# Routed experts in half-size slots, two slots of different experts per unit, and row order that makes long runs in memory

## The chip, the cores and the metric

One core of one Trainium2 chip runs the whole program as one launch. The metric is device time in microseconds, the median of several runs. The profile is that of one execution.

## The reference

Input is x of 32 graphs with 256 nodes and 128 features, and one weighted adjacency matrix per graph. Four residual stages follow, each on a layer norm of x: a graph network (gnn0), a feed-forward stage whose two layers add one of 16 routed experts per half graph (ffn0), graph attention with 8 heads (gnn1), and the stage that this case is about:

```python
shared = gelu(x @ W1s + b1s) @ W2s + b2s
rw = softmax(x @ Wr)                    # 8 experts
topw, topi = top_k(rw, 2)
topw = topw / sum(topw)
mask = sum(one_hot(topi, 8) * topw)
h = gelu(einsum('bsd,edf->bsef', x, W1p) + b1p)      # 128 -> 512
priv = einsum('bsef,efd->bsed', h, W2p) + b2p        # 512 -> 128
return shared + einsum('bsed,bse->bsd', priv, mask)
```

All is fp32. There are 8192 nodes (tokens), so 16384 pairs of a token and a chosen expert. Only the chosen experts are computed.

## The kernel before, in words

x stays in on-chip memory as `X`, 128 partitions by 64 tiles of 128 features; token number is tile x 128 + partition. Each stage is a block in which every engine runs its own loop (`sweep`): iteration i of an engine's body does the parts of units i, i-1, i-2 and so on that are its own (`at(k)` is unit i-k), and engines wait for one another by counting semaphores. The first iterations are written out, the middle ones are a hardware loop of two iterations per turn with a branch at L62.

Setup loads x in eight chunks of 8 tiles on the SP queue (L1702, L1709), every piece of 512 bytes, one row of one token, since neighbouring rows lie in different partitions. gnn0 then loads each graph's adjacency (`a_AT`, L205) and one routed weight (`WC` from `WrT`, L207) on the same queue; GpSimd adds the self loop (L270) before the first matmul.

`route` computes the shared expert, picks two experts per token, counts the place of each row in its expert's region, and GpSimd scatters rows of 129 words (128 features, and the number of the output row in the last) to `rows_in` in device memory by indirect DMA (L1199). At its end VectorE turns the counts into a table with one entry per slot: the expert (`slot_e`) and the first row (`slot_row`). A slot is 256 consecutive rows of one expert's region; 16384 / 256 + 8 = 72 slots are always enough, and all 72 are run. Each region's end is padded with one slot of zero rows (`padding`, made by a memset at L1183).

`experts` runs over the slots. SP loads slot s (L1510, first row read into a register). In iteration i:

- TensorE transposes slot i-1 (into `p_x`), multiplies slot i-4 by its W2 (L1593, eight matmuls) and slot i-2 by its W1 (L1601, four matmuls with 256 columns). Each fp32 matmul leaves two records.
- VectorE takes slot i-5: copies the row numbers to `to2` (L1522), reads the expert number (L1500), adds the bias b2 to the product (`y`, L1525). Then slot i-1: reads the expert number, copies the expert's W1 to `W1_here` (L1529), copies the transposed rows to `xT` (L1531); then it moves the row numbers on, `to1` (L1535) and `to0` (L1539).
- ScalarE applies Gelu with the expert's bias to slot i-3, four times 256 columns (L1571), after one read of the expert number.
- GpSimd scatters slot i-5 to `rows_out`, 128 rows per indirect DMA (L1553).

Reading the expert number is `value_load`, an instruction of the engine's own queue that brings a number from on-chip memory into a register, followed by register arithmetic and a range check; the register then gives the address in `W1`, `b1`, `W2` or `b2`.

`combine` runs over 8 units of 1024 tokens with two buffers: SP loads the two experts' rows of a unit (L1644, two DMAs of 512 KB), ScalarE and VectorE weight and add them (L1670, L1655, L1660), and ScalarE's queue stores the unit (L1674).

Of the kernel before, what the change touches and what calls it, by code (L numbers as in the profile page):

```python
# [93 lines left out]
def one(ap):  # L94
    return ap.rearrange("p a d -> p (a d)")
# [947 lines left out]
def route(nc, outer, X, ident, mhalf, lneps, weights, slot_e, slot_row, rows_in, route_weights, weights_in, expert_weights, expert_weights_in, d):  # L1043


    with ExitStack() as ctx:
# [86 lines left out]
        def pad(eng, experts):  # L1133

            eng.wait_ge(table, 3)
            for e in experts:
                r = eng.value_load(last[0:1, e:e + 1], min_val=0, max_val=ROWS - SLOT)
                eng.dma_start(rows_in[bass.ds(r, SLOT), :].rearrange("(t p) d -> p t d", p=P),
                              padding[:, e * TILES:(e + 1) * TILES, :]).then_inc(padded, 16)
            eng.wait_ge(padded, 16 * EXPERTS)  # L1140

        with nc.Block() as block:
            @block.sync
            def _(sp):

                W1e, b1e, W2e, b2e = expert_weights
                sp.dma_start(W1e[:, :, :], d["e_W1"].rearrange("e p f -> p e f")).then_inc(expert_weights_in, 16)
                sp.dma_start(W2e[:, :, :].rearrange("p e (f n) -> p (e f) n", n=D), d["e_W2"].rearrange("e (f p) n -> p (e f) n", p=P)).then_inc(expert_weights_in, 16)
                sp.dma_start(b1e[:, :, :], d["e_b1T"]).then_inc(expert_weights_in, 16)
                sp.dma_start(b2e[:, :, :], d["e_b2x2"].partition_broadcast(P)).then_inc(expert_weights_in, 16)  # L1150

                sp.wait_ge(consts, 11)
                sp.wait_ge(table, 1)
                for k in range(SPARE_TILES):
                    r = EXPERTS * REGION + k * P
                    sp.dma_start(rows_in[r:r + P, :], padding[:, EXPERTS * TILES + k, :]).then_inc(spare_rows, 16)
                sp.wait_ge(spare_rows, 16 * SPARE_TILES)
                pad(sp, range(0, EXPERTS, 2))

            @block.gpsimd  # L1160
            def _(pool):
# [16 lines left out]
                for k in range(CHOICES):  # L1178
                    made(pool.iota(target[:, :, :, k * TILES:(k + 1) * TILES], [[NODES, GRAPHS], [P, TILES]], base=k * TOKENS, channel_multiplier=1))
# [275 lines left out]
def experts(nc, outer, ident, slot_e, slot_row, rows_in, rows_out, expert_weights, weights_in):  # L1455

    with ExitStack() as ctx:
# [15 lines left out]
        W1_here = two("e_W1_here", [P, FF])  # L1473
# [25 lines left out]
        def expert(eng, s):  # L1499
            return eng.value_load(one(slot_e[0:1, bass.ds(pair(s), 1), par(s):par(s) + 1]), min_val=0, max_val=EXPERTS - 1)  # L1500

        with nc.Block() as block:
            @block.sync
            def _(sp):
                def body(at):
                    if s := at(0):
                        sp.wait_ge(kept, count(s, 1, back=2))
                        sp.wait_ge(x_turned, count(s, 1, back=2))
                        r = sp.value_load(one(slot_row[0:1, bass.ds(pair(s), 1), par(s):par(s) + 1]), min_val=0, max_val=ROWS - SLOT)
                        sp.dma_start(xg[par(s)][:, :, :], rows_in[bass.ds(r, SLOT), :].rearrange("(t p) d -> p t d", p=P)).then_inc(rows_here[par(s)], 16)  # L1510

                sweep(sp, 0, body, SLOTS)

            @block.vector
            def _(dve):
                dve.wait_ge(weights_in, 64)

                def body(at):
                    if s := at(5):
                        dve.wait_ge(scattered[par(s)], 16 * TILES * pair(s))  # L1520
                        dve.wait_ge(moved, count(s, 1))
                        dve.tensor_copy(to2[par(s)][:, :], to1[par(s)][:, :]).then_inc(aimed, 1)  # L1522
                        e = expert(dve, s)
                        dve.wait_ge(product, count(s, 1))
# [11 lines left out]
                    if s := at(1):  # L1536
                        dve.wait_ge(rows_here[par(s)], loads(s))
# [3 lines left out]
                sweep(dve, 5, body, SLOTS)  # L1541

            @block.gpsimd
            def _(pool):
                def body(at):
                    if s := at(5):
                        pool.wait_ge(aimed, count(s, 1))
                        pool.wait_ge(result, count(s, 1))
# [7 lines left out]
                sweep(pool, 5, body, SLOTS)  # L1556
                for b in range(2):
                    pool.wait_ge(scattered[b], 16 * TILES * (SLOTS // 2))

            @block.scalar  # L1560
            def _(act):
                act.wait_ge(weights_in, 64)

                def body(at):
                    if s := at(3):
                        e = expert(act, s)
                        act.wait_ge(product, count(s, 1, back=2))
                        for f in range(4):
                            if f % 2 == 0:
                                act.wait_ge(hidden, count(s, 2, f // 2 + 1))  # L1570
# [3 lines left out]
                sweep(act, 3, body, SLOTS)  # L1574

            @block.tensor
            def _(pe):
                pe.wait_ge(weights_in, 64)

                def body(at):  # L1580
                    if s := at(1):
                        pe.wait_ge(rows_here[par(s)], loads(s))
# [13 lines left out]
                    if s := at(2):  # L1596
                        pe.wait_ge(x_sb, count(s, 1))
                        pe.wait_ge(W1_ready, count(s, 1))
                        pe.wait_ge(gelu, count(s, 4, back=2))
                        for f in range(4):  # L1600
                            mm = nc.tensor.matmul(p_h[par(s)][f // 2][:, (f % 2) * NODES:(f % 2 + 1) * NODES], W1_here[par(s)][:, f * P:(f + 1) * P],  # L1601
                                                  xT[par(s)][:, :], start=True, stop=True)
                            if f % 2:
                                mm.then_inc(hidden, 1)

                sweep(pe, 4, body, SLOTS)
# [6 lines left out]
def combine(nc, outer, X, weights, rows_out, out):  # L1613

    with ExitStack() as ctx:
# [12 lines left out]
        yt = rows_out[0:CHOICES * TOKENS, :].rearrange("(k j v t p) d -> k j v p t d", k=CHOICES, v=2, t=UNIT, p=P)  # L1628
        ot = out.rearrange("g n d -> (g n) d").rearrange("(j v t p) d -> j v p t d", v=2, t=UNIT, p=P)
# [51 lines left out]
def setup(nc, outer, X, x_rest_in, gnn0_weights, gnn0_weights_in, ident, mhalf, lneps, rmseps, epsi, WC, WS, biases, ids, d):  # L1681

    with ExitStack() as ctx:
# [13 lines left out]
        with nc.Block() as block:  # L1697
            @block.sync
            def _(sp):
                xt = d["x"].rearrange("g (t p) d -> p (g t) d", p=P)  # L1700
# [58 lines left out]
def program(nc, d, out):  # L1759
    with ExitStack() as outer:  # L1760
# [29 lines left out]
        slot_e = sb("slot_e", [1, SLOTS // 2, 2], I32)  # L1790
        slot_row = sb("slot_row", [1, SLOTS // 2, 2], I32)
# [49 lines left out]
```

## Time and profile before

| what | us |
|---|---|
| median of 3 runs | 1547.66 (1546.37 to 1553.25) |
| the profiled execution | 1551.69 |
| its span, first to last instruction | 1549.5 |
| expert stage, from 1214 to 1498 | 284 |
| combine stage, from 1498 to the end | 51.5 |

TensorE is busy for 1361.3 us of the span (88%), VectorE for 1106.7 (71%), ScalarE for 1010.1 (65%), GpSimd for 557.1 (36%). Such a share is a mean over stages that differ; busy time does not hold what an engine's queue does by itself, such as register reads, branches and the issuing of DMAs. In the rows below an engine's name with a q is its queue. "Idle before" is time in which the engine did no work, with what ended it; "issue" there means that nothing the profile shows was waited for.

### The profile page before, as it was taken

To read this page: it belongs to the slowest core of one execution; us is meant where nothing else is said; L and a number is where in the kernel's file an instruction comes from. 1 tells how busy PE (TensorE), PEld (TensorE's weight loads), DVE (VectorE), ACT (ScalarE), POOL (GpSimd) and SP (SyncE) were. 2 spreads that over 40 slices of the span, in tenths; PEclk is the share of its full clock that TensorE was granted. 3 is DMA by queue.
4 is the path that set the end of the run, shared out by engine and by line. 5 is a ranking of instruction groups with operands and counts; after the bars stand their busy time and mean duration, and the time that the engine had idled before them with its cause. 6 is when DMAs were issued, how large, how long until landed. Compare 5 with 4: busy or idle time off the path is not lost. (4 is left out here: it accounts for less than half of the span.)

```text
span 1549.5 us, 40252 instructions
## 1 busy us (share of the span) xinstructions
PE 1361.3 (88%) x9480; PEld 1167.9 (75%) x9481; DVE 1106.7 (71%) x4475; ACT 1010.1 (65%) x2903; POOL 557.1 (36%) x869
## 2 busy tenths in 40 slices
PE   2999979999759999999999999969998599999940
PEld 1677769999728887778777788868888499999940
DVE  2999965666479998989898999767777344444435
ACT  0666646666459999999999999835454244444433
POOL 2778731111321121111121100027778355555530
PEclk9999989999869999999999999979999799999985
DMA  8323210000111111010111110043111322222239
GB/s 218 96 94 95 95 32 2 0 0 0 32 42 26 25 33 26 25 26 24 28 36 27 25 25 18 2 143 80 51 50 56 71 71 70 73 69 71 71 88 264
DMA packets 104622, 88.25 MB, mean 57 GB/s; under 512 B 10294, under 2 KB 89014, under 8 KB 104374
## 3 DMA queue, kind: packets, MB, share of 16 engines
q1 hardware_dynamic: 85286, 63.21, 15.1%
q0 software_dynamic: 8704, 17.91, 3.7%
q10 hardware_dynamic: 10512, 5.90, 1.5%
q14 instruction: 90, 0.74, 0.2%
q8 instruction: 30, 0.49, 0.1%
HBM read 56.50 MB, written 24.20 MB: 52 GB/s over the span
## 5 line engine op out<-in xcount | busy, mean ns | idle before, releaser
L890 PE MATMUL c_po<-c_V,c_ET 128*128 128x128 f32 x2048 | 275.2, 277 | 3.9 <-DVE c_z L691 1.3
L795 ACT ACTIVATE c_E<-c_L,c_shift 128x256 f32<-128x256 f32 x512 | 259.5, 517 | 0.0
L890 PEld LDWEIGHTS c_po<-c_V,c_ET 128*128 128x128 f32 x2048 | 248.6, 192 | 12.1 <-DVE c_z L691 6.6
L1571 ACT ACTIVATE e_hT<-e_ph,e_b 128x256 f32<-128x256 f32 x288 | 118.7, 470 | 173.4 <-PE e_ph L1601 172.5
L660 DVE CUSTOM_DVE_ANT_0 c_L<-c_pk,c_mask 128x256 f32<-128x256 f32 x512 | 206.2, 414 | 4.8 <-PE c_pk L848 4.6
L691 DVE SCALAR_TENSOR_TENSOR c_z<-c_po,c_inv,c_z 128x128 f32<-128x128 f32 x448 | 155.3, 347 | 45.9 <-ACT c_E L795 18.2
L667 DVE SCALAR_TENSOR_TENSOR c_L<-c_L 128x512 f32<-128x512 f32 x256 | 170.4, 675 | 2.2 <-PE c_pk L848 1.3
L781 ACT COPY c_ET<-c_pe 128x512 f32<-128x512 f32 x256 | 149.2, 583 | 32.6 <-PE c_pe L104 31.4
L1553 POOL DMA_INDIRECT rows_out<-e_y,e_to x144 | 140.0, 972 | 57.4 <-issue 57.4
L756 POOL TENSOR_TENSOR c_ve<-c_mv,lneps 128x2 f32<-128x2 f32 x32 | 15.9, 498 | 388.6 <-DVE c_mv L717 388.6
L104 PE MATMUL c_pe<-ident,c_E 128*128 128x128 f32 x1024 | 153.6, 273 | 0.0
L1593 PE MATMUL e_py<-e_W,e_hT 128*128 x1152 | 140.6, 275 | 0.5 <-issue 0.4
L1199 POOL DMA_INDIRECT rows_in<-d_pay,d_row x128 | 126.6, 989 | 35.5 <-issue 30.0
L1601 PE MATMUL e_ph<-e_xT,e_W_here 128*128 128x256 f32 x576 | 138.2, 383 | 0.0
L1593 PEld LDWEIGHTS e_py<-e_W,e_hT 128*128 128x128 f32 x1152 | 134.5, 192 | 1.0 <-issue 0.9
L858 PE MATMUL c_pv<-c_values_w,c_fT 128*128 128x512 f32 x256 | 132.2, 598 | 0.1
L848 PE MATMUL c_pk<-c_head_keys,c_queriesT 128*128 128x256 bf16 x512 | 100.6, 280 | 28.1 <-DVE c_top L660 22.1
L104 PEld LDWEIGHTS c_pe<-ident,c_E 128*128 128x128 f32 x1024 | 118.3, 141 | 7.1 <-issue 2.2
L501 PEld LDWEIGHTS b_py<-b_hT,b_W_here 128*128 128x128 f32 x1024 | 120.5, 193 | 3.6 <-issue 2.0
L501 PE MATMUL b_py<-b_hT,b_W_here 128*128 128x128 f32 x1024 | 120.8, 276 | 1.4 <-issue 1.4
L470 ACT ACTIVATE b_hT<-b_py,biases 128x128 f32<-128x128 f32 x256 | 80.0, 363 | 61.0 <-PE b_py L501 48.6
L848 PEld LDWEIGHTS c_pk<-c_head_keys,c_queriesT 128*128 128x128 bf16 x512 | 43.5, 99 | 100.9 <-DVE c_top L660 65.8
(225 smaller groups left out, 2758.2 us busy)
## 6 DMA issues: line engine op xcount, KB each, us to landing
e_xg<-rows_in SPq DMA_DIRECT2D x72, 129.0 KB
a_AT<-in_adjT SPq DMA_DIRECT2D x32, 256.0 KB, 2.7
WC<-in_WrT SPq DMA_DIRECT2D x32, 256.0 KB, 2.8
c_AN<-in_adj SPq DMA_DIRECT2D x32, 256.0 KB, 2.6
f_y<-rows_out SPq DMA_DIRECT2D x16, 512.0 KB, 5.8
X<-in_x SPq DMA_DIRECT2D x8, 512.0 KB, 7.5
out<-X ACTq DMA_DIRECT2D x8, 512.0 KB, 4.7
c_queriesT<-c_qkT SPq DMA_DIRECT2D x32, 96.0 KB
```

Source lines behind the costliest of these rows:

```text
L104: return nc.tensor.transpose(out, in_, ident)
L501: mm = nc.tensor.matmul(p_y[l][:, (2 * k + t) * P:(2 * k + t + 1) * P], W_here[l][par(g)][:, t, m * HID + k * P:m * HID + (k + 1) * P], hT ...
L660: dve.tensor_tensor_reduce(L[par(g)][:, t, h, :], p_k[h % 2][:, t * NODES:(t + 1) * NODES], mask[par(g)][:, t, :], 1.0, -3.4e38, ALU.add, ...
L667: dve.scalar_tensor_tensor(out=e, in0=e, scalar=LEAK, in1=e, op0=ALU.mult, op1=ALU.max).then_inc(leaky, 1)
L691: dve.scalar_tensor_tensor(out=z[par(g)][:, t * D:(t + 1) * D], in0=p_o[i % 2][:, c:c + D], scalar=inv[par(g)][:, n:n + 1], in1=base, op0= ...
L781: act.copy(ET[w % 2][:, :], p_e[w % 2][:, :]).then_inc(e_sb, 1)
L795: act.activation(E[par(g)][:, t, h, :], L[par(g)][:, t, h, :], ACT.Exp, bias=shift[par(g)][:, n:n + 1], accum_out=total[par(g)][:, n:n + 1 ...
L848: mm = nc.tensor.matmul(p_k[h % 2][:, t * NODES:(t + 1) * NODES], queriesT[par(g)][:, h, t * P:(t + 1) * P], head_keys[par(g)][:, h, :], s ...
L890: mm = nc.tensor.matmul(p_o[i % 2][:, c:c + D], ET[w % 2][:, (2 * k + m) * P:(2 * k + m + 1) * P], V[par(g)][:, m, n % HEADS, :], start=(m ...
L1553: pool.indirect_dma_start(out=rows_out, out_offset=bass.IndirectOffsetOnAxis(ap=to2[par(s)][:, t:t + 1], axis=0), in_=y[par(s)][:, t, :], ...
L1593: mm = nc.tensor.matmul(p_y[par(s)][:, t * D:(t + 1) * D], hT[par(s)][:, f, t * P:(t + 1) * P], one(W2[:, bass.ds(e, 1), f * D:(f + 1) * D ...
L1601: mm = nc.tensor.matmul(p_h[par(s)][f // 2][:, (f % 2) * NODES:(f % 2 + 1) * NODES], W1_here[par(s)][:, f * P:(f + 1) * P], xT[par(s)][:, ...
```

## The change

A slot becomes 128 rows. 16384 / 128 + 8 = 136 slots are always enough; two neighbouring slots of the table, whose experts may differ, make one unit of 256 rows, so `experts` runs over 68 units. Every step that depends on the expert is done once per half: SP reads two first rows and issues two loads of 128 rows; VectorE reads the expert number four times, adds the bias in two halves and copies two W1; ScalarE applies Gelu in eight pieces of 128 columns; TensorE reads two expert numbers and does the first layer in eight matmuls of 128 columns. The padding is half as long.

The second part is the order of tokens in memory. The host lays x out as partition, tile, feature, and reorders the output back; `rows_out` gets the same order through the row numbers made by the iota at L1179. A chunk of 8 tiles is then one piece of 4 KB in each partition, when x is loaded, when `rows_out` is read in `combine`, and when the result is stored; the pieces of neighbouring partitions are 32 KB apart. In on-chip memory every token is where it was.

```diff
-SLOT = TILES * P
+SLOT = P
...
-SPARE_TILES = EXPERTS * TILES
+SPARE_TILES = EXPERTS
...
-PAD_TILES = EXPERTS * TILES + SPARE_TILES
+PAD_TILES = EXPERTS + SPARE_TILES
+UNITS_E = SLOTS // TILES
...
-                eng.dma_start(rows_in[bass.ds(r, SLOT), :].rearrange("(t p) d -> p t d", p=P),
-                              padding[:, e * TILES:(e + 1) * TILES, :]).then_inc(padded, 16)
+                eng.dma_start(rows_in[bass.ds(r, SLOT), :], padding[:, e, :]).then_inc(padded, 16)
...
-                    made(pool.iota(target[:, :, :, k * TILES:(k + 1) * TILES], [[NODES, GRAPHS], [P, TILES]], base=k * TOKENS, channel_multiplier=1))
+                    made(pool.iota(target[:, :, :, k * TILES:(k + 1) * TILES], [[TILES, GRAPHS], [1, TILES]], base=k * TOKENS, channel_multiplier=GRAPHS * TILES))
...
-        W1_here = two("e_W1_here", [P, FF])
+        W1_here = two("e_W1_here", [P, TILES, FF])
...
-                        r = sp.value_load(one(slot_row[0:1, bass.ds(pair(s), 1), par(s):par(s) + 1]), min_val=0, max_val=ROWS - SLOT)
-                        sp.dma_start(xg[par(s)][:, :, :], rows_in[bass.ds(r, SLOT), :].rearrange("(t p) d -> p t d", p=P)).then_inc(rows_here[par(s)], 16)
+                        for t in range(TILES):
+                            r = sp.value_load(one(slot_row[0:1, bass.ds(pair(s), 1), par(s) * TILES + t:par(s) * TILES + t + 1]), min_val=0, max_val=ROWS - SLOT)
+                            sp.dma_start(xg[par(s)][:, t, :], rows_in[bass.ds(r, SLOT), :]).then_inc(rows_here[par(s)], 16)
...
-                        e = expert(dve, s)
-                        dve.wait_ge(product, count(s, 1))
-                        dve.tensor_tensor(y[par(s)][:, :, :].rearrange("p t d -> p (t d)"), p_y[par(s)][:, 0:TILES * D], one(b2[:, bass.ds(e, 1), :]), ALU.add).then_inc(result, 1)
+                        for t in range(TILES):
+                            e = expert(dve, s, t)
+                            if t == 0:
+                                dve.wait_ge(product, count(s, 1))
+                            dve.tensor_tensor(y[par(s)][:, t, :], p_y[par(s)][:, t * D:(t + 1) * D], one(b2[:, bass.ds(e, 1), 0:D]), ALU.add).then_inc(result, 1)
...
-                        e = expert(dve, s)
-                        dve.wait_ge(hidden, count(s, 2, back=2))
-                        dve.tensor_copy(W1_here[par(s)][:, :], one(W1[:, bass.ds(e, 1), :])).then_inc(W1_ready, 1)
+                        for t in range(TILES):
+                            e = expert(dve, s, t)
+                            if t == 0:
+                                dve.wait_ge(hidden, count(s, 2, back=2))
+                            dve.tensor_copy(W1_here[par(s)][:, t, :], one(W1[:, bass.ds(e, 1), :])).then_inc(W1_ready, 1)
...
-                        e = expert(act, s)
...
-                        for f in range(4):
-                            if f % 2 == 0:
-                                act.wait_ge(hidden, count(s, 2, f // 2 + 1))
-                            act.activation(hT[par(s)][:, f, :], p_h[par(s)][f // 2][:, (f % 2) * NODES:(f % 2 + 1) * NODES], ACT.Gelu,
-                                           bias=b1[:, bass.ds(e, 1), f]).then_inc(gelu, 1)
...
+                        for t in range(TILES):
+                            e = expert(act, s, t)
+                            act.wait_ge(hidden, count(s, 2, t + 1))
+                            for f in range(4):
+                                act.activation(hT[par(s)][:, f, t * P:(t + 1) * P], p_h[par(s)][t][:, f * P:(f + 1) * P], ACT.Gelu,
+                                               bias=b1[:, bass.ds(e, 1), f]).then_inc(gelu, 1)
...
-                        pe.wait_ge(gelu, count(s, 4))
-                        pe.wait_ge(result, count(s, 1, back=2))
-                        e = expert(pe, s)
-                        for t in range(TILES):
+                        pe.wait_ge(result, count(s, 2, back=2))
+                        for t in range(TILES):
+                            e = expert(pe, s, t)
+                            pe.wait_ge(gelu, count(s, 8, 4 * t + 4))
...
-                        for f in range(4):
-                            mm = nc.tensor.matmul(p_h[par(s)][f // 2][:, (f % 2) * NODES:(f % 2 + 1) * NODES], W1_here[par(s)][:, f * P:(f + 1) * P],
-                                                  xT[par(s)][:, :], start=True, stop=True)
...
+                        for t in range(TILES):
+                            for f in range(4):
+                                mm = nc.tensor.matmul(p_h[par(s)][t][:, f * P:(f + 1) * P], W1_here[par(s)][:, t, f * P:(f + 1) * P],
+                                                      xT[par(s)][:, t * P:(t + 1) * P], start=True, stop=True)
+                            mm.then_inc(hidden, 1)
...
-        yt = rows_out[0:CHOICES * TOKENS, :].rearrange("(k j v t p) d -> k j v p t d", k=CHOICES, v=2, t=UNIT, p=P)
-        ot = out.rearrange("g n d -> (g n) d").rearrange("(j v t p) d -> j v p t d", v=2, t=UNIT, p=P)
+        yt = rows_out[0:CHOICES * TOKENS, :].rearrange("(k p j v t) d -> k j v p t d", k=CHOICES, v=2, t=UNIT, p=P)
+        ot = out.rearrange("p (j v t) d -> j v p t d", v=2, t=UNIT)
...
-        "x": v["x"],
+        "x": c(v["x"].reshape(GRAPHS * TILES, P, D).transpose(1, 0, 2)),
```

## Rows read from the trace of the kernel before

**Rows 1.** Stretches: us; busy TensorE, weight loads, VectorE, ScalarE, GpSimd; clock; DMA.

```profile
1214.00:1498.00 284.00, 272.53 (x1872) 252.38 (x1872) 116.41 (x432) 118.73 (x288) 153.77 (x216) 0.98 0.24 67
1290.00:1350.00 60.00, 60.00 (x421) 55.92 (x420) 26.03 (x97) 26.39 (x64) 34.32 (x49) 1.00 0.25 71
1498.00:1549.50 51.50, 0.00 (x0) 0.00 (x0) 27.04 (x72) 19.57 (x64) 0.00 (x0) 0.50 0.92 245
```

**Rows 2.** Instructions by time, VectorE, expert stage: start, length, what [idle before].

```profile
1341.04 0.43 DVE L1529 COPY e_W_here<-e_W 128x512 f32 x1 [1.30 <-PE e_ph L1601]
1341.38 0.42 DVE L1531 COPY e_xT<-e_px 128x256 f32<-128x256 f32 x1
...
1342.39 0.17 DVE L1522 COPY e_to<-e_to 128x2 int32<-128x2 int32 x1 [0.28 <-issue]
1343.26 0.42 DVE L1525 TENSOR_TENSOR e_y<-e_py,e_b 128x256 f32<-128x256 f32 x1 [0.70 <-PE e_py L1593]
1344.77 0.43 DVE L1529 COPY e_W_here<-e_W 128x512 f32 x1 [1.08 <-PE e_ph L1601]
...
1345.91 0.17 DVE L1522 COPY e_to<-e_to 128x2 int32<-128x2 int32 x1
1346.78 0.42 DVE L1525 TENSOR_TENSOR e_y<-e_py,e_b 128x256 f32<-128x256 f32 x1 [0.70 <-PE e_py L1593]
1348.51 0.43 DVE L1529 COPY e_W_here<-e_W 128x512 f32 x1 [1.30 <-PE e_ph L1601]
```

**Rows 3.** Instructions by time, TensorE, the same stretch.

```profile
1340.95 1.95 PE L1593 MATMUL e_py<-e_W,e_hT 128*128 x16
...
1342.73 1.89 PE L1601 MATMUL e_ph<-e_xT,e_W_here 128*128 128x256 f32 x8
```

**Rows 4.** Instructions by time, combine stage.

```profile
1507.23 1.23 DVE L1660 TENSOR_TENSOR X<-X,f_y 128x1024 f32<-128x1024 f32 x1 [0.29 <-ACT f_y L1670]
...
1515.68 0.40 ACT L1670 ACTIVATE f_y<-f_y,weights 128x128 f32<-128x128 f32 x1 [4.94 <-DMA f_y<-rows_out]
...
1518.26 1.22 DVE L1660 TENSOR_TENSOR X<-X,f_y 128x1024 f32 x1 [0.24 <-ACT f_y L1670]
...
1539.78 1.22 DVE L1660 TENSOR_TENSOR X<-X,f_y 128x1024 f32 x1 [0.35 <-ACT f_y L1670]
```

**Rows 5.** Stretches with heavy transfers, columns as in rows 1.

```profile
11.00:22.00 11.00, 0.00 (x0) 0.00 (x0) 5.49 (x23) 1.28 (x1) 0.92 (x2) 1.00 1.20 293
1022.00:1026.00 4.00, 0.00 (x0) 0.00 (x0) 3.59 (x17) 0.00 (x0) 1.31 (x3) 0.50 1.04 390
1026.00:1032.00 6.00, 4.83 (x15) 3.95 (x16) 4.03 (x28) 2.22 (x5) 0.00 (x0) 0.50 1.06 295
```

**Rows 6.** Instructions by time, VectorE, stage ffn0.

```profile
299.92 0.42 DVE L409 TENSOR_TENSOR b_tmp<-b_pout,b_bo 128x256 f32<-128x256 f32 x1
300.85 0.43 DVE L416 COPY b_W_here<-WC 128x512 f32 x1 [0.50 <-issue]
301.67 0.43 DVE L416 COPY b_W_here<-WC 128x512 f32 x1 [0.40 <-issue]
302.44 0.43 DVE L416 COPY b_W_here<-WC 128x512 f32 x1 [0.34 <-issue]
```

**Rows 7.** Instructions by time, ScalarE, stage ffn0.

```profile
304.74 1.39 ACT L470 ACTIVATE b_hT<-b_py,biases 128x128 f32<-128x128 f32 x4 [0.34 <-PE b_py L501]
```

**Rows 8.** Instructions by time, the start.

```profile
4.38 13.65 SPq L1709 DMA_DIRECT2D X<-in_x  x7
...
26.11 0.86 POOL L270 TENSOR_TENSOR a_AT<-a_AT,epsi 128x128 f32<-128x128 f32 x2 [5.27 <-DMA a_AT<-in_adjT]
```

**Rows 9.** DMA issues: queue, count, KB each, median us from issue to landing.

```profile
a_AT<-in_adjT SPq DMA_DIRECT2D x32, 256.0 KB, 2.7
WC<-in_WrT SPq DMA_DIRECT2D x32, 256.0 KB, 2.8
```

**Rows 10.** Instructions by time, the start of route and of the expert stage.

```profile
1019.34 3.50 POOL L1183 MEMSET d_padding<- 128x4096 f32 x1
...
1020.78 2.10 DVE L1225 TENSOR_SCALAR d_ve<-d_mv 128x8 f32<-128x8 f32 x1
...
1214.19 0.43 DVE L1529 COPY e_W_here<-e_W 128x512 f32 x1 [9.54 <-PEq L1142]
```

More of the change, by code:

```diff
@@ L1155, in _ @@
                     r = EXPERTS * REGION + k * P
-                    sp.dma_start(rows_in[r:r + P, :], padding[:, EXPERTS * TILES + k, :]).then_inc(spare_rows, 16)
+                    sp.dma_start(rows_in[r:r + P, :], padding[:, EXPERTS + k, :]).then_inc(spare_rows, 16)
                 sp.wait_ge(spare_rows, 16 * SPARE_TILES)
@@ L1497, in experts, with expert @@
         aimed = sem("e_aimed")
-        def expert(eng, s):
-            return eng.value_load(one(slot_e[0:1, bass.ds(pair(s), 1), par(s):par(s) + 1]), min_val=0, max_val=EXPERTS - 1)
+        def expert(eng, s, t):
+            return eng.value_load(one(slot_e[0:1, bass.ds(pair(s), 1), par(s) * TILES + t:par(s) * TILES + t + 1]), min_val=0, max_val=EXPERTS - 1)
         with nc.Block() as block:
@@ L1536, in body @@
                     if s := at(1):
-                        dve.wait_ge(rows_here[par(s)], loads(s))
+                        dve.wait_ge(rows_here[par(s)], TILES * loads(s))
                         dve.wait_ge(moved, count(s, 1, back=2))
                         dve.tensor_copy(to0[par(s)][:, :], xg[par(s)][:, :, D].bitcast(I32)).then_inc(kept, 1)
-                sweep(dve, 5, body, SLOTS)
+                sweep(dve, 5, body, UNITS_E)
             @block.gpsimd
@@ L1547, in body @@
                         pool.wait_ge(aimed, count(s, 1))
-                        pool.wait_ge(result, count(s, 1))
+                        pool.wait_ge(result, count(s, 2))
                         pool.wait_ge(relay, count(s, 1, back=2))
@@ L1581, in body @@
                     if s := at(1):
-                        pe.wait_ge(rows_here[par(s)], loads(s))
+                        pe.wait_ge(rows_here[par(s)], TILES * loads(s))
                         pe.wait_ge(x_sb, count(s, 1, back=1))
@@ L1597, in body @@
                         pe.wait_ge(x_sb, count(s, 1))
-                        pe.wait_ge(W1_ready, count(s, 1))
-                        pe.wait_ge(gelu, count(s, 4, back=2))
-                        for f in range(4):
-                            mm = nc.tensor.matmul(p_h[par(s)][f // 2][:, (f % 2) * NODES:(f % 2 + 1) * NODES], W1_here[par(s)][:, f * P:(f + 1) * P],
-                                                  xT[par(s)][:, :], start=True, stop=True)
-                            if f % 2:
-                                mm.then_inc(hidden, 1)
-                sweep(pe, 4, body, SLOTS)
+                        pe.wait_ge(W1_ready, count(s, 2))
+                        pe.wait_ge(gelu, count(s, 8, back=2))
+                        for t in range(TILES):
[3 more added lines that the diff above has]
+                            mm.then_inc(hidden, 1)
+                sweep(pe, 4, body, UNITS_E)
 UNIT = 4 * TILES
@@ L1699, in _ @@
             def _(sp):
-                xt = d["x"].rearrange("g (t p) d -> p (g t) d", p=P)
+                xt = d["x"]
                 xs = X[:, :, :, :].rearrange("p j b (t d) -> p (j b t) d", d=D)
@@ L1789, in program @@
         weights = sb("weights", [P, GRAPHS // 2, 2, CHOICES * TILES])
-        slot_e = sb("slot_e", [1, SLOTS // 2, 2], I32)
-        slot_row = sb("slot_row", [1, SLOTS // 2, 2], I32)
+        slot_e = sb("slot_e", [1, SLOTS // 4, 4], I32)
+        slot_row = sb("slot_row", [1, SLOTS // 4, 4], I32)
         rows_in = nc.dram_tensor("rows_in", (ROWS, ROW), F32).ap()
@@ L1836 @@
     d = {k: nc.dram_tensor("in_" + k, a.shape, mybir.dt.from_np(a.dtype), kind="ExternalInput").ap() for k, a in arrays.items()}
-    out = nc.dram_tensor("out", (GRAPHS, NODES, D), F32, kind="ExternalOutput").ap()
+    out = nc.dram_tensor("out", (P, GRAPHS * TILES, D), F32, kind="ExternalOutput").ap()
     program(nc, d, out)
     r = run(nc, [{"in_" + k: c(a) for k, a in arrays.items()}], core_ids=[0])
-    return r.results[0]["out"]
+    return c(r.results[0]["out"].transpose(1, 0, 2)).reshape(GRAPHS, NODES, D)
```

8 lines of the change are left out of this document (4 added, 4 removed).

## The prediction

> **What bounds the kernel now.** I read the page first: TensorE has the largest busy share, but that is an average, so I then took busy time by stretch. In the expert stage it is solid: 60.00 us of TensorE work in 60 us, VectorE at 26.03 [rows 1]. The stage takes 284.0 us for 72 slots, and the weights copy W1_here (L1529) recurs every (1348.51 - 1341.04) / 2 = 3.735 us [rows 2]. That is one slot: two transposes, 16 second-layer matmul records (1.95 us), 8 first-layer records of 256 columns (1.89) [rows 3]. 72 x 3.735 = 268.9; the other 284.0 - 268.9 = 15.1 us are filling and draining.
>
> The combine stage at the end is different: TensorE idle, DMA at 245 GB/s [rows 1], ScalarE and with it VectorE waiting up to 4.94 us for rows_out to land [rows 4]. It is bound by transfers. So is the start [rows 5].
>
> One thing is hidden by the averages: VectorE is busy under half of the expert stage, yet it is not free for the other half. Between the copy to2 (L1522) and the addition y (L1525) stand 0.87 us in both slots shown (1342.39 to 1343.26, 1345.91 to 1346.78), though the copy takes 0.17. The profile books 0.70 of it as a wait for the product, but that slot's second-layer matmuls ended at 1340.95 + 1.95 = 1342.90, 0.36 us before the addition at 1343.26 began [rows 2, 3]. What stands between the two in the code is the reading of the expert number into a register, which the engine's queue does in order. The kernel already has a place with several such reads in a row, stage ffn0: its copies of the same 128x512 shape, each behind a read, start at 300.85, 301.67 and 302.44, so 0.82 and 0.77 us apart, with the idle time booked to "issue" [rows 6]. Without a read the next instruction follows such a copy after 0.34 us (1341.04 to 1341.38) [rows 2].
>
> **The change part by part.**
>
> *VectorE in the expert stage.* Before, one turn held two reads; after, it holds four, one more copy of 128x512, and the addition in two halves. I take the turn in order, at the pace of its queue with no wait at all:
> - to2 to first addition, one read: 0.87 [rows 2]
> - first addition to second, one read: not in the trace; between 0.77 (read and copy) and 0.87; I take 0.82, the copy pair of ffn0 with the same code shape [rows 2, 6]
> - second addition to first W1 copy, one read: 0.93, as 299.92 to 300.85, an addition, a read and such a copy [rows 6]
> - first W1 copy to second, one read: 0.82, bounds 0.77 and 0.87 [rows 2, 6]
> - second W1 copy over xT, to1 and to0 to the next to2: 1.35 and 1.14 in the two slots shown, the longer with the loop's branch; mean 1.245 [rows 2]
>
> Sum 0.87 + 0.82 + 0.93 + 0.82 + 1.245 = 4.685 us per unit. Bounds: 0.87 + 0.77 + 0.93 + 0.77 + 1.14 = 4.48, and 0.87 + 0.87 + 0.93 + 0.87 + 1.35 = 4.89. The same count before: 0.87 + 0.93 + 1.245 = 3.05, under 3.735, which is why TensorE set the pace and the reads cost nothing. That cover of 0.7 us is used up by the first added read.
>
> *The other engines per unit.* TensorE's first layer becomes 16 records of 128 columns; the second layer has that shape and takes 1.95 in place of 1.89, so TensorE would need 3.735 + 0.06 = 3.80 [rows 3]. It also reads the expert twice on its queue; one read is hidden now, and the 4.685 - 3.80 = 0.9 us that it will wait for xT and W1_here cover a second (up to 0.87). ScalarE: four 128x128 activations with a read among them took 1.39 [rows 7], so eight take about 2.8. SP has two reads and two DMA issues for one, with a turn of 4.7 to do them in and loads that start two units ahead. GpSimd's two scatters per unit are as they were, only 136 for 144. All lie under VectorE's 4.685. Behind VectorE's late xT stand the next transposes, and behind its late W1_here the first layer: what is late next is TensorE, then everything.
>
> Stage: 68 x 4.685 = 318.6 against 268.9, filling and draining as before: **+49.7 us**, bounds 68 x 4.48 - 268.9 = +35.7 and 68 x 4.89 - 268.9 = +63.6.
>
> *Rows in 4 KB pieces, start.* The same queue shows the two rates in one stretch: while the expert weights with 2 KB runs load, 390 GB/s; in the next six microseconds, with the 512-byte runs of W2, 295. The load of x in 512-byte runs goes at 293 [rows 5]. No 4 KB run is shown; I take 390. The seven chunks of x after the first are 3.67 MB: 12.5 us at 293, 9.4 at 390, so 3.1 us, and the first chunk 0.4 more. SP, which spent 13.65 us issuing the seven, is also free sooner [rows 8], so the first adjacency load leaves before the queue is empty. GpSimd's first addition on it, at 26.11 after 5.27 us of waiting [rows 8], comes about **4 us** earlier, and the whole of gnn0 with it. Bounds: 0 if the runs make no difference, 8 if the 5.27 us of waiting and some 3 of SP's issuing are both gone.
>
> *Combine.* Two units (3.15 MB) take (1539.78 - 1507.23) / 3 = 10.85 us, 290 GB/s. In that the third unit's load lands 7.2 us after the first unit's last addition ended (1507.23 + 1.23 = 1508.46 to 1515.68), then come 3.8 us of arithmetic [rows 4]. Load and the store beside it are 1.57 MB, 5.4 us at 290 GB/s, so 1.8 are issue and landing; at 390 they are 4.0 + 1.8 + 3.8 = 9.6. Three such pairs save 3.8; the first load (1.05 MB, 3.6 to 2.7) 0.9, the last store (1.8 to 1.3) 0.5, and the last unit's load, late by the same share, some 0.8: **-6 us**. Bounds: 0, and -11, where all 12.6 MB go at 390 rather than 290 GB/s (32.3 for 43.4 us).
>
> Here the Trainium skill speaks against the change twice. On the page "DMA: Bandwidth & Descriptors", section "Specifications", it gives 512 bytes as the smallest transfer for line rate; by that both ends would gain nothing, and the sum would be about +48 in place of +38. This trace disagrees: 295 at 512 bytes and 390 at 2 KB [rows 5]. The same page, section "Latency and other measured facts", warns of row pitches that are large powers of two (207 GB/s at 512 KiB). The change makes a pitch of 32 KB between partitions; the load of WrT has one of 64 KB now and lands in 2.8 us, the contiguous adjacency of the same 256 KB in 2.7 [rows 9], so the trace shows no loss at this size.
>
> *Route.* Half the padding: the memset of 128x4096 takes 3.50 us, and VectorE's 128x8 operation beside it is held for 2.10, to the memset's end [rows 10]. Half as wide, it ends 1.75 earlier: **-1.7 us**, bounds 0 and -1.75. The slot table doubles in length, some 3 us more on VectorE at the end of the stage (an estimate: its long single-partition operations double), hidden: VectorE idles 9.54 us there [rows 10]; without that cover it would cost the 3. Spare rows and padding writes are halved and lie beside the scatters: nothing.
>
> Sum: 49.7 - 4 - 6 - 1.7 = **+38.0 us**. The profiled execution took 1551.69 us around a span of 1549.5; the median of the runs is 1547.66, 4 us under it. So 1547.7 + 38.0 = **1586 us**, and 1590 for a profiled execution.
>
> **The rivals.**
>
> *A. The reads hide (faster).* If the added reads cost VectorE's queue only what lies beside its arithmetic, TensorE keeps the pace: 68 x 3.80 = 258.4, so -10.5, and with ends and route -11.7: 1525 us. For it: TensorE fills 60 of 60 us, and busy time leaves VectorE half free [rows 1]. Against: the places where reads stand bare [rows 2, 6]. It decides at (268.9 + 11.7) / 68 = 4.13 us per unit: below it the kernel is faster. The lower bound of my sum is 4.48.
>
> *B. The ends gain nothing.* VectorE's turn as forecast, but 4 KB runs at a 32 KB pitch move no faster than 512-byte runs do: +49.7 - 1.7 = 1596 us. The skill's two rules above would have it so. Against: the two rates and the two landings [rows 5, 9].
>
> *C. TensorE's own reads stand bare as well.* Should its queue not run far enough ahead, its 3.80 and two reads of up to 0.87 add to 5.54 per unit: 68 x 5.54 = 376.7, so +107.8, less 11.7: 1644 us. For it: the second read now sits between two matmul groups. Against: one read per slot is there now and TensorE shows no gap [rows 1].
>
> **How the numbers follow.** Forecast 0.82, A 0.06, B 0.07, C 0.03, no difference (a turn near 4.13) 0.02. About 0.5% (8 us) is what a measurement of this kernel can tell from no change. The forecast's own range: +35.7 with the ends' best (-8 - 11 - 1.75) gives 1563; +63.6 with the ends at half (-6) gives 1605; B lies inside, A and C are left out. Range 1562 to 1606. Faster 0.06, same 0.04, slower 0.90.
>
> **What would show it.** After: W1_here copies in pairs 0.8 us apart, one pair every 4.5 to 4.9 us; idle time of VectorE there booked to "issue"; TensorE busy near 80% of the stage and waiting for e_xT or e_W_here; first adjacency addition near 22 us; combine near 45 us, x and rows_out at 350 GB/s or more. It is wrong if the turn is under 4.13 us, if TensorE is still solid, or if the granted clock falls to its lower level in the stage because TensorE pauses each turn (it is 1.00 now [rows 1]).

## The result, and the profile after

The changed kernel takes 1603.95 us (median of 4 runs, 1601.72 to 1607.66) against 1548.38 for the kernel before (4 runs beside it): a ratio of 1.0356, 95% interval 1.0324 to 1.0389. It is slower by 55.6 us; forecast was +38, with 1562 to 1606 as the range. The profiled execution took 1607.66 us around a span of 1605.8, 56.3 more than the span of before.

From its first W1 copy on, the expert stage grew from 284.6 to 346.2 us (+61.7). All that lies ahead of it is 1.6 us shorter, and the combine stage went from 50.7 to 47.0 (-3.7). First the busy time by stretch, of the changed kernel, with the columns of [rows 1]: the middle of the expert stage, the combine stage, five microseconds of the load of x, and one microsecond of the combine's first loads.

```profile
1300.00:1360.00 60.00, 51.95 (x409) 46.92 (x410) 27.89 (x97) 27.84 (x99) 27.30 (x36) 1.00 0.18 54
1558.00:1605.80 47.80, 0.00 (x0) 0.00 (x0) 27.05 (x72) 19.58 (x64) 0.00 (x0) 0.50 0.72 263
10.00:15.00 5.00, 0.00 (x0) 0.00 (x0) 3.15 (x12) 0.00 (x0) 0.00 (x0) 1.00 1.01 390
1561.00:1562.00 1.00, 0.00 (x0) 0.00 (x0) 0.00 (x0) 0.00 (x0) 0.00 (x0) 0.50 1.03 422
```

TensorE, solid before [rows 1], now works 51.95 of 60 us. VectorE is busy for 27.89 of 60 and looks half free, as it did before. It is nevertheless the bound, and the instructions by time show it (changed kernel, VectorE, expert stage; columns as in [rows 2]):

```profile
1380.01 0.29 DVE L1528 TENSOR_TENSOR e_y<-e_py,e_b 128x128 f32<-128x128 f32 x1 [0.71 <-issue]
1380.85 0.29 DVE L1528 TENSOR_TENSOR e_y<-e_py,e_b 128x128 f32<-128x128 f32 x1 [0.55 <-issue]
1381.85 0.43 DVE L1534 COPY e_W_here<-e_W 128x512 f32 x1 [0.71 <-issue]
1382.69 0.43 DVE L1534 COPY e_W_here<-e_W 128x512 f32 x1 [0.41 <-issue]
1383.03 0.42 DVE L1536 COPY e_xT<-e_px 128x256 f32<-128x256 f32 x1
...
1384.69 0.29 DVE L1528 TENSOR_TENSOR e_y<-e_py,e_b 128x128 f32<-128x128 f32 x1 [0.69 <-issue]
...
1386.50 0.43 DVE L1534 COPY e_W_here<-e_W 128x512 f32 x1 [0.68 <-issue]
1387.34 0.67 DVE L1534 COPY e_W_here<-e_W 128x512 f32 x1 [0.41 <-issue]
...
1391.76 0.43 DVE L1534 COPY e_W_here<-e_W 128x512 f32 x1 [0.71 <-issue]
```

Each of the four instructions that follow a read of an expert number has 0.41 to 0.71 us of idle time ahead of it, all booked to "issue": the engine waited for no other one. Two turns take 1391.76 - 1381.85 = 9.91 us; the mean over the middle of the stage is 4.956 per unit. One thing was not in the forecast: in every second turn the second W1 copy takes 0.67 us and not 0.43.

The waits, changed kernel, 1240 to 1530 us (engine, what it was to produce, its line, what ended the wait: us in total, times, longest):

```profile
ACT e_hT L1576 <- PE e_ph L1607: 156.3, 59, 2.8
...
DVE e_y L1528 <- issue: 73.6, 118, 0.7
DVE e_W_here L1534 <- issue: 64.2, 116, 0.7
PEld e_py L1598 <- issue: 61.3, 116, 0.8
```

VectorE's two kinds of waits make 137.8 us, none of them ended by another engine. TensorE's weight loads wait for "issue" too, at L1598, where TensorE itself reads an expert number ahead of each group: a sign for rival C, to be settled below.

The sequencer of VectorE is where the time goes. The rows of line 1500, the read, in ten microseconds (changed kernel; operation, count, ns shortest, median and longest):

```profile
L1500 DVEq FUSED_REGOPS  x17: 57/93/190, 1380.0 to 1389.9; - x17
L1500 DVEq TENSOR_LOAD <-slot_e x8: 300/302/310, 1380.1 to 1389.2; - x8
L1500 DVEq SEQ_ASSERT  x8: 23/23/23, 1380.7 to 1389.7; - x8
```

A read is a load of 0.30 us, register arithmetic of up to 0.19, and an assertion that the number lies in its range.

The start, route and combine, instructions by time (answering to [rows 8], [rows 10] and [rows 4]; changed kernel):

```profile
3.63 4.70 SPq L1714 DMA_DIRECT2D X<-in_x  x7
...
23.54 0.86 POOL L270 TENSOR_TENSOR a_AT<-a_AT,epsi 128x128 f32<-128x128 f32 x2 [4.91 <-DMA a_AT<-in_adjT]
...
1017.28 1.79 POOL L1183 MEMSET d_padding<- 128x2048 f32 x1
...
1212.56 0.43 DVE L1534 COPY e_W_here<-e_W 128x512 f32 x1 [5.94 <-PEq L1142]
...
1566.02 1.23 DVE L1665 TENSOR_TENSOR X<-X,f_y 128x1024 f32<-128x1024 f32 x1 [0.29 <-ACT f_y L1675]
...
1573.17 0.40 ACT L1675 ACTIVATE f_y<-f_y,weights 128x128 f32<-128x128 f32 x1 [4.63 <-DMA f_y<-rows_out]
...
1576.15 1.23 DVE L1665 TENSOR_TENSOR X<-X,f_y 128x1024 f32 x1 [0.64 <-ACT f_y L1675]
...
1597.84 1.23 DVE L1665 TENSOR_TENSOR X<-X,f_y 128x1024 f32 x1 [0.46 <-ACT f_y L1675]
```

SP issues the seven chunks of x in 4.70 us, not 13.65 [rows 8]. From 10 to 15 us data come at 390 GB/s, against 293 from 11 to 22 us before [rows 5]; but over the whole start, from 4 to 22 us, the mean is 336 GB/s for 308. The first adjacency addition comes 26.11 - 23.54 = 2.6 us earlier. The memset takes 1.79 for 3.50 [rows 10]. In the combine two units take 10.13 us at first (1566.02 to 1576.15) and 10.6 on the mean of three pairs, for 10.85 before [rows 4].

### The profile page after: what moved, and what is told of

Read it like the earlier page. It is cut to its first block and busy times, and to the rows that moved or that the text cites. A ratio compares the mean times of both kernels' runs of the same rounds, so it can differ in the third digit from the quotient of the medians.

```text
span 1605.8 us, 43570 instructions
## 1 busy us (share of the span) xinstructions
PE 1385.4 (86%) x9920; PEld 1184.5 (74%) x9921; DVE 1149.1 (72%) x4587; ACT 1045.3 (65%) x3159; POOL 555.5 (35%) x857
## 5 line engine op out<-in xcount | busy, mean ns | idle before, releaser
L1576 ACT ACTIVATE e_hT<-e_ph,e_b 128x128 f32<-128x128 f32 x544 | 154.1, 369 | 198.7 <-PE e_ph L1607 198.7
L1598 PE MATMUL e_py<-e_W,e_hT 128*128 x1088 | 154.7, 286 | 38.8 <-ACT e_hT L1576 26.0
L1598 PEld LDWEIGHTS e_py<-e_W,e_hT 128*128 128x128 f32 x1088 | 131.2, 191 | 64.6 <-issue 64.5
L1607 PE MATMUL e_ph<-e_xT,e_W_here 128*128 128x128 f32 x1088 | 133.9, 277 | 0.0
L1607 PEld LDWEIGHTS e_ph<-e_xT,e_W_here 128*128 128x128 f32 x1088 | 128.4, 194 | 0.0
L1534 DVE COPY e_W_here<-e_W 128x512 f32 x136 | 65.5, 482 | 81.0 <-issue 71.1
```

The source lines that it names most:

```text
L1576: act.activation(hT[par(s)][:, f, t * P:(t + 1) * P], p_h[par(s)][t][:, f * P:(f + 1) * P], ACT.Gelu, bias=b1[:, bass.ds(e, 1), f]).then_i ...
L1598: mm = nc.tensor.matmul(p_y[par(s)][:, t * D:(t + 1) * D], hT[par(s)][:, f, t * P:(t + 1) * P], one(W2[:, bass.ds(e, 1), f * D:(f + 1) * D ...
L1607: mm = nc.tensor.matmul(p_h[par(s)][t][:, f * P:(f + 1) * P], W1_here[par(s)][:, t, f * P:(f + 1) * P], xT[par(s)][:, t * P:(t + 1) * P], ...
```

## The experiments

Every kernel here computes the whole of the reference; ratios are to the kernel before, run beside it.

**1. The two halves of the change apart.** The kernel before with the new token order alone, and the changed kernel with the old one.

```diff
...
-        yt = rows_out[0:CHOICES * TOKENS, :].rearrange("(k j v t p) d -> k j v p t d", k=CHOICES, v=2, t=UNIT, p=P)
+        yt = rows_out[0:CHOICES * TOKENS, :].rearrange("(k p j v t) d -> k j v p t d", k=CHOICES, v=2, t=UNIT, p=P)
...
-                xt = d["x"].rearrange("g (t p) d -> p (g t) d", p=P)
+                xt = d["x"]
...
```

> The kernel before with the order of tokens in memory alone changed (4 KB runs at both ends), slots of 256 rows. If the trace of the whole change is read rightly, the start gives about 2.6 us and combine about 3.7, so -6 us, near 1542, ratio 0.996. If the ends give what the prediction said (-10), near 1538. If the long runs at a 32 KB pitch cost something that the expert stage hid in the reading, 1548 or more.

> The changed kernel with the old order of tokens: half-size slots alone. Theory of the reads: the expert stage is longer by the 61.7 us that the two traces show, so about 1610 us; the turn of VectorE stays at 4.9 us. If the new order of rows (scattered rows 32 KB apart) is what slowed the expert stage beyond the forecast of +49.7, this stays near 1598.

The ends alone: 1543.13 us, ratio 0.9941 (0.9928 to 0.9954), 9.5 us less. The slots alone: 1613.35, ratio 1.0392 (1.0372 to 1.0412), 60.7 more. 0.9941 x 1.0392 = 1.0331, at the lower part of the interval of the whole change: the two halves are near to independent, and the loss is the slots'. VectorE's turn is 4.957 us with the old token order too, so the new order did not slow the expert stage. With the ends alone the first adjacency addition comes at 22.37 us, 3.7 earlier than before.

**2. Reads or pieces?** The kernel before, its 72 slots kept; addition and W1 copy are cut into two halves. In one kernel each half has a read ahead of it, in the other one read serves both (it stands behind `if t == 0:`, like the wait in the diff of the four reads). No column more is computed in either. Of the kernel with four reads, the part on the W1 copy:

```diff
...
-                        e = expert(dve, s)
-                        dve.wait_ge(hidden, count(s, 2, back=2))
-                        dve.tensor_copy(W1_here[par(s)][:, :], one(W1[:, bass.ds(e, 1), :])).then_inc(W1_ready, 1)
+                        for t in range(TILES):
+                            e = expert(dve, s)
+                            if t == 0:
+                                dve.wait_ge(hidden, count(s, 2, back=2))
+                            dve.tensor_copy(W1_here[par(s)][:, t * 2 * P:(t + 1) * 2 * P], one(W1[:, bass.ds(e, 1), t * 2 * P:(t + 1) * 2 * P])).then_inc(W1_ready, 1)
...
```

> The kernel before, 72 slots of 256 rows, with the arithmetic as it was, but the bias addition and the copy of W1 done in two halves, each half after a read of the expert number of its own: four reads per slot on VectorE in place of two, no more columns worked on. Theory of the reads: a turn near 4.7 us, 72 x (4.7 - 3.735) = +70, about 1615 us. Rival, that the second copy of W1 and the other arithmetic make the turn: no more than 5 us over before.

> The same halves with one read for both of them: two reads per slot as before. Theory of the reads: a turn of VectorE near 3.5 us, under TensorE's 3.735, so within 5 us of before, 1548. If cutting the work in pieces is what costs, the time is near that of the kernel with four reads.

Four reads: 1609.79 us, ratio 1.0374 (1.0354 to 1.0393). The same halves with two reads: 1553.38, ratio 1.0006 (0.9994 to 1.0018). Two added reads alone bring a loss as large as that of the change (57.1 us); the smaller pieces bring nothing. The four-read kernel, VectorE by time:

```profile
1382.25 0.29 DVE L1527 TENSOR_TENSOR e_y<-e_py,e_b 128x128 f32<-128x128 f32 x1 [0.68 <-issue]
1383.02 0.29 DVE L1527 TENSOR_TENSOR e_y<-e_py,e_b 128x128 f32<-128x128 f32 x1 [0.48 <-issue]
1383.96 0.29 DVE L1533 COPY e_W_here<-e_W 128x256 f32 x1 [0.65 <-issue]
1384.72 0.49 DVE L1533 COPY e_W_here<-e_W 128x256 f32 x1 [0.47 <-issue]
```

The distances are 0.77, 0.94 and 0.76 us, with instructions as short as 0.29: what sets them is the read, not the work behind it. The halves without a second read stand as one row of two, and the wait is for TensorE again:

```profile
1381.68 0.56 DVE L1535 COPY e_W_here<-e_W 128x256 f32 x2 [0.94 <-PE e_ph L1607]
```

**3. One load for both experts.** The changed kernel with VectorE reading its two expert numbers by a single load into two registers, and then with TensorE and ScalarE doing so as well.

```diff
+        def both_experts(eng, s):
+            return nc.values_load_multi_w_load_instructions(one(slot_e[0:1, bass.ds(pair(s), 1), par(s) * TILES:par(s) * TILES + TILES]), engines=[eng.engine],
+                                                            min_val=0, max_val=EXPERTS - 1)[1]
...
-                        for t in range(TILES):
-                            e = expert(dve, s, t)
+                        es = both_experts(dve, s)
+                        for t, e in enumerate(es):
...
```

> The changed kernel, in which VectorE alone reads the two expert numbers of a unit with one instruction into two registers (they lie side by side in the table), so two reads per unit in place of four, all arithmetic kept. Theory of the reads: VectorE's turn falls from 4.9 by about 2 x 0.5 us to 3.9, near TensorE's 3.8, about -65 us against the changed kernel: near 1540 where before takes 1548, ratio 0.99 to 1.00. Rival, that a read's time goes by the numbers read: no gain over the changed kernel, ratio 1.036.

> The same one read for two experts on TensorE and ScalarE too. If TensorE's own reads between its matmul groups (0.4 us idle before each group in the trace of the changed kernel) stand bare once VectorE is out of the way, this is faster than with VectorE alone by up to 0.4 us per unit, 27 us, ratio about 0.975 to 0.985. If they lie under the wait for VectorE, it is the same as with VectorE alone.

1588.58 us, ratio 1.0250 (1.0224 to 1.0277), and 1586.89, ratio 1.0249 (1.0224 to 1.0273). About 16 us came back, not the whole: the cost goes by the numbers read more than by the loads. The read's line in the first of the two kernels:

```profile
L1503 DVEq FUSED_REGOPS  x13: 57/190/190, 1380.3 to 1389.7; - x13
L1503 DVEq SEQ_ASSERT  x8: 23/23/23, 1381.2 to 1389.3; - x8
L1503 DVEq TENSOR_LOAD <-slot_e x5: 527/530/539, 1380.4 to 1389.8; - x5
```

Two numbers load in 0.53 us where one takes 0.30, so the second costs 0.23, and arithmetic and assertion come once for each number still. That the other two engines' reads change nothing speaks against rival C.

**4. No range check.** What is left of a read beside the load is the check that the number lies between 0 and the last expert. The changed kernel with that check left out: on all engines, and on VectorE alone. Nothing then stops a number out of range; here `route` itself writes the table, with 0 to 7 only.

```diff
-            return eng.value_load(one(slot_e[0:1, bass.ds(pair(s), 1), par(s) * TILES + t:par(s) * TILES + t + 1]), min_val=0, max_val=EXPERTS - 1)
+            return nc.values_load(one(slot_e[0:1, bass.ds(pair(s), 1), par(s) * TILES + t:par(s) * TILES + t + 1]), engines=[eng.engine],
+                                  min_val=0, max_val=EXPERTS - 1, skip_runtime_bounds_check_because="route writes only 0 to EXPERTS - 1 into the table")
```

> The changed kernel with the four reads of VectorE, and the reads of TensorE and ScalarE, one at a time as in the change, but without the range check behind each read (the table holds only 0 to 7). In the trace the check's register arithmetic and its assertion are 0.28 of the 0.72 us that a read holds the queue. Theory of the reads: VectorE's turn 4.96 - 4 x 0.28 = 3.84, at TensorE's pace, so about 68 x 1.0 = 68 us less than the changed kernel, ratio about 0.99 to 1.00 against before. If the load itself, and not what follows it, is what holds the queue, no gain, 1.036.

> The changed kernel with the range check left out on VectorE's four reads per unit alone; TensorE and ScalarE keep it on their two each. Theory (VectorE's queue alone set the pace): as without any check, a turn near 3.8 us, 1535 to 1540 us, a ratio of 0.990 to 0.994. Rival (once VectorE is fast, TensorE's own two reads with their checks stand between its matmul groups, up to 2 x 0.28 us more per unit): up to 68 x 0.56 = 38 us more, 1573 us, a ratio of 1.014, and TensorE under 60 of 60 us in the middle of the stage.

On all engines: 1535.43 us, ratio 0.9897 (0.9876 to 0.9917). On VectorE alone: 1535.25, ratio 0.9907 (0.9881 to 0.9933). Both are about 1% faster than the kernel before. The kernel with the check dropped on VectorE alone: a stretch of the expert stage, two instructions of VectorE by time, and the read's line.

```profile
1300.00:1360.00 60.00, 60.00 (x533) 59.82 (x532) 37.09 (x126) 35.77 (x126) 34.04 (x48) 1.00 0.24 69
```

```profile
1384.74 0.98 DVE L1538 COPY e_W_here<-e_W 128x512 f32 x2 [0.45 <-PE e_ph L1611]
1385.63 0.42 DVE L1540 COPY e_xT<-e_px 128x256 f32<-128x256 f32 x1
```

```profile
L1503 DVEq FUSED_REGOPS  x10: 57/61/93, 1380.1 to 1388.6; - x10
L1503 DVEq TENSOR_LOAD <-slot_e x10: 299/304/430, 1380.2 to 1388.7; - x10
```

TensorE is solid again with all its own reads and checks in place, so rival C is out. None of TensorE's weight loads at the second layer waits for "issue" any more (61.3 us in the changed kernel). The second copy follows the first after 0.98 - 0.43 = 0.55 us, not 0.838: the check was some 0.28 of the read. Four of them make 1.12 us per unit, and the turn fell by as much, from 4.956 to 3.84. The profile now books VectorE's idle time ahead of the W1 copies to TensorE (e_ph), but at 0.45 us it is hardly longer than with no check on any engine (0.40 to 0.43, booked to "issue"), where the read alone makes it: the two engines are about level here, and VectorE has no room to spare.

**5. Is it the slots that gain then, or the check?** The check left out of the kernel with the ends alone, whose slots have 256 rows (the same edit of the read).

> Slots of 256 rows with the new token order at both ends, and no range check behind any read of an expert number. Theory (what the lean reads gave the changed kernel was the lifting of a bound that the old slots never had: TensorE already sets the pace of 3.735 us per slot, the two reads of VectorE lie beside it): nothing beyond the ends' own gain, a ratio of 0.994 as measured with the check, 1543 us, within 3 us. Rival (the check costs every slot something, 0.28 us in each read, whatever the pace): 72 x 0.28 = 20 us less or more, a ratio of 0.981 or lower; then the two slots per unit are worth nothing by themselves.

1542.42 us, ratio 0.9942 (0.9920 to 0.9964), as with the check (0.9941). Where TensorE sets the pace the check costs nothing. So it is the slots that gain once their reads are light. The same edit on the slots is the first of experiment 4: its interval, 0.9876 to 0.9917, does not touch this one. With the check dropped on VectorE alone the intervals overlap, the medians (1535.25 and 1542.42) being 7.2 us apart; by the turns it is 68 x 3.84 = 261.1 against 268.9, 7.8 less.

**6. The long second copy.** The changed kernel with GpSimd's scatters held back until both W1 copies of the same turn are done.

```diff
+                        if n := at(1):
+                            pool.wait_ge(W1_ready, count(n, 2))
```

> The changed kernel, in which GpSimd issues the two scatters of a unit only after VectorE has made the two copies of W1 of that turn. In the trace the second copy took 0.67 in place of 0.43 us in every second turn, while GpSimd was issuing a scatter. If the two hold each other up, the copies are 0.43 again and the turn 0.13 shorter: -8 us against the changed kernel, ratio 1.031 against before. If the hold only moves to another of VectorE's copies, the ratio stays 1.036.

1594.95 us, ratio 1.0299 (1.0274 to 1.0325), 9.0 us less than the changed kernel. The two intervals just touch, so the turn has to decide. In the changed kernel the copy of 0.67 us at 1387.34 runs over the end of an issue (second row below), while the copy of 0.43 at 1381.85 lies wholly inside one (first row). So it is not any issue beside a copy that counts: from 1240 to 1480 us all 24 copies that run over an issue's end take 0.67 or 0.68, and the 24 inside one and the 48 over its start take 0.43, as do the 64 inside one in the kernel before. With the later scatters the two are apart, and every copy takes 0.43 (second fence).

```profile
1381.56 0.99 POOL L1558 DMA_INDIRECT rows_out<-e_y,e_to  x1 [0.15 <-issue]
...
1386.65 1.13 POOL L1558 DMA_INDIRECT rows_out<-e_y,e_to  x1 [0.47 <-issue]
```

```profile
1385.76 0.43 DVE L1534 COPY e_W_here<-e_W 128x512 f32 x1 [0.41 <-issue]
1387.01 0.98 POOL L1560 DMA_INDIRECT rows_out<-e_y,e_to  x1 [0.47 <-issue]
```

The mean turn fell from 4.956 to 4.84 us: the hold was 0.12 of it, half of the 0.24 by which every second turn's copy was longer.

**7. The pitch.** The kernel with the ends alone, and 8 empty rows more per partition: pieces 36 KB apart, not 32.

```diff
+PITCH = GRAPHS * TILES + 8
...
-                    made(pool.iota(target[:, :, :, k * TILES:(k + 1) * TILES], [[TILES, GRAPHS], [1, TILES]], base=k * TOKENS, channel_multiplier=GRAPHS * TILES))
+                    made(pool.iota(target[:, :, :, k * TILES:(k + 1) * TILES], [[TILES, GRAPHS], [1, TILES]], base=k * P * PITCH, channel_multiplier=PITCH))
...
```

> The kernel before with the new order of tokens alone, but eight empty rows after each partition's 64, so 4 KB runs at a pitch of 36 KB in place of 32 KB, for x, the expert rows and the result. If the power of two in the pitch slows the transfers, start and combine are shorter than with 32 KB, ratio under 0.990. If it doesn't matter at this size, the ratio is that of 32 KB, 0.994.

1542.56 us, ratio 0.9949 (0.9930 to 0.9968), against 0.9941 at 32 KB. No difference.

**8. A version with all of it.** The changed kernel with one load for both experts on three engines, no range check, and the later scatters.

> The changed kernel with all that the runs showed against the bare reads: one instruction for the two experts of a unit on VectorE, TensorE and ScalarE, no range check, and GpSimd's scatters after the copies of W1. VectorE's turn is then about 3.4 us and TensorE should set the pace near 3.85: about 75 us less than the changed kernel, near 1530 where before takes 1548, ratio 0.985. If TensorE's pauses for its own reads stay, about 0.4 us per unit more: ratio 1.00.

1532.09 us, ratio 0.9870 (0.9853 to 0.9887): the fastest of all, and clear of the ends alone (0.9928 to 0.9954). Against the two edits of the read alone (0.9897) the intervals touch, so what the later scatter and the shared load add there stays open; TensorE is at 60.00 of 60 us in both. Here VectorE does have room: it waits 48.2 us over 58 turns for TensorE ahead of the W1 copies, 0.83 each, and the turn is 3.80 us.

## Why the prediction was right, and where it missed

The mechanism was right: VectorE's reads of the expert number, hidden before, set the pace of the changed stage. Its size was short: +61.7 us in the stage for a forecast +49.7, and 55.6 in all for 38. That 1603.95 us still lies inside the range, 2 us under its upper end, is in part luck: the turn was above its own bound, and a shorter filling and draining, which was not forecast, made up for it.

- **VectorE's turn: the mis-sized term.** Forecast 4.685 us with an upper bound of 4.89; measured 4.956, beyond the bound. By parts, forecast and measured: to2 to first addition 0.87 and 0.868; addition to addition 0.82 and 0.838; addition to W1 copy 0.93 and 0.988; W1 copy to W1 copy 0.82 and 0.838; from there to the next to2 1.245 and 1.424. The four parts with reads are near the rows they came from. Of the last part's 0.18, about 0.12 is the copy held at the end of GpSimd's issue (experiment 6). I had read W1 copy to xT as 0.34 [rows 2], in a kernel whose W1 copies lie inside an issue and not over its end. The other 0.06 stays open: with the later scatters the turn with the loop's branch still takes 1387.22 - 1385.76 = 1.46 from there to to2, for 1.35 before. The 0.06 more ahead of the W1 copy was not tried by itself; it went by a single row of ffn0 [rows 6].
- **Filling and draining.** I took them as before, 15.1 us (284.6 - 268.9 = 15.7 from the first W1 copy on). They are 346.2 - 68 x 4.956 = 9.2, by the same count. So the turn's miss of 68 x 0.271 = 18.4 us was lessened by 6.5, to the 12 by which the stage missed. No run shows why they were shorter.
- **TensorE and ScalarE under VectorE's pace.** Right. TensorE was busy at 51.95 of 60, 87% rather than the 80% I named, and its clock stayed at its upper level (1.00). With VectorE out of its way (experiment 8) it took 3.80 us per unit, as forecast.
- **Start.** Forecast -4, first addition near 22; it came at 23.54 (-2.6), with the ends alone at 22.37 (-3.7). The ten traces with 4 KB pieces have it between 22.1 and 24.4, the four with 512-byte pieces between 25.8 and 26.2. SP's issuing fell by 9 us, but the rate was 390 for a part of the load only; from 5 to 10 us it was 293, where before had 337. The adjacency load left at 18.17 and not 21.37, 3.2 us sooner, and what came last was still the wait for it (4.91 us for 5.27). How the gain divides between rate and earlier issue was not tried.
- **Combine.** Forecast -6, in this trace -3.7. Of the ten traces with 4 KB pieces this one's 47.0 us is among the longest: the ten have 45.7 to 47.7, the four with 512-byte pieces 50.7 to 51.6, so about -5. The third unit's load landed 1573.17 - (1566.02 + 1.23) = 5.92 us after the first's last addition, forecast 5.8. But the arithmetic behind it took 1576.15 + 1.23 - 1573.17 = 4.2 for 3.8, and the last pair took 1597.84 - 1586.84 = 11.0 with its loads at high rates; why that pair gained nothing was not tried. By the medians the two ends give 9.5 us together, forecast 10 (experiment 1): their sum was right.
- **Route.** The memset became 1.71 us shorter, as forecast, but the stage's end moved by less than what was gained ahead of it. Profiles of kernels that are the same up to there have the first W1 copy anywhere from 1205.5 to 1214.5 us, so one trace can't tell a term of 1.7. The longer slot table lay hidden as forecast: VectorE still idles 5.94 us there, for 9.54 before.
- **Rival A** (the reads hide) did not come about, but its price nearly held, and its point of decision did: with a turn of 3.80, below the 4.13 named, the expert stage takes 274.9 us (experiment 8), 9.7 less than before for the 10.5 named.
- **Rival B** (the ends gain nothing) is out: 9.5 us. Of the two rules of the Trainium skill cited for it ("DMA: Bandwidth & Descriptors"), that of 512 bytes as enough for line rate disagrees with the 293 GB/s of [rows 5] against 390 and 422 in stretches of the changed kernel, and that of pitches in large powers of two shows no effect at 32 KB (experiment 7).
- **Rival C** (TensorE's own reads stand bare) is out: TensorE is solid with its reads and checks as they were (experiment 4). Its "issue" waits came with VectorE's lateness: they are gone there.

## What to carry to other kernels

A busy share of half does not mean that an engine has room: count, per turn, the register reads between its instructions. Price each at the distance between two instructions that have only a read between them, and hold the sum against the pace of the engine that bounds. When a change that should pay is lost to such reads, look at what a read consists of before giving the change up; here the check of the range was 0.28 of some 0.8 us, and without it the loss of 3.6% became a gain of 1%, 0.6% of which are the ends. Where a queue is the bound, another engine's DMA issue whose end falls onto one of its copies counts too.

## What the runs showed of the hardware that was not expected

- A read of one number into a register of VectorE is a load of 0.30 us and, with the range check, 0.28 more. Two numbers in one load take 0.53.
- A 128x512 copy of VectorE between on-chip buffers takes 0.43 us alone, and as much inside GpSimd's issue of an indirect DMA or over the start of one. Over the end of an issue it takes 0.67, and that issue 1.13 rather than 0.98. The Trainium skill, on the page "GPSIMD Engine Reference", section "Key points", says that GpSimd shares its SBUF interfaces with VectorE, with contention for VectorE's instructions in a mode with two ports or with two inputs from SBUF. The 24 held copies agree with a shared interface; that the other 72 beside an issue were not held shows that it depends on where in the issue the copy falls. Which of the two forms this copy would be, no run here shows.
